# Four changes to a fused graph network kernel: mask ends counted in the sorted layout, list branches in groups, rows added by VectorE, messages split around a sort

### What is the reference?

```python
x = ln(x + gnn0(x, edge_index, edge_attr_16))  # segment_sum(relu([x[dst], ea16] @ W1 + b1) @ W2 + b2, src)
x = ln(x + gnn1(x, edge_index))                # softmax attention over the edges of src, 4 heads
x = ln(x + gnn2(x, src, dst, edge_weight))     # segment_sum(x[dst] * weight, src) @ W
x = ln(x + gnn3(x, edge_attr_32, edge_index))  # relu mlp of (1 + eps) * x + segment_sum(relu(x[src] + ea32), dst)
```

### What does the change do?

`PF` and `QB` were made by 28 scans over the broadcast masks, once for each of the two sorted orders. Now two scans over 128 x 196 tiles and a small matmul make them in the sorted layout, and they are broadcast by DMA as `NS` and `NE` are. GpSimd's branches for the list are nested in groups of seven. In the third layer VectorE adds the turned rows to `D`, which TensorE accumulated before. `AHEAD` goes from 4 to 3, and the other four message blocks follow the list's sort instead of running in its turns. The loads of the second and third dense parts are issued earlier.

```diff
-AHEAD = 4
+AHEAD = 3
-    return b % 2 if b < AHEAD else 0
+    return (b if b < AHEAD else b + 1) % 2
...
-                for m, o in ((0, NS), (1, NE)):
+                for m, o in enumerate((NS, NE, PF, QB)):
                     for c in range(C):
                         sp.dma_start(o[F * c:F * c + F, :],
                                      mask_d[i][m:m + 1, c * J:(c + 1) * J].to_broadcast([F, J])).then_inc(mask_in, 16)
...
+                groups = [(g, g + 7 if g + 7 < nb else nb + 2) for g in range(0, nb, 7)]
+                for g, e in groups:
+                    with pool.If(listed[0] > max(g - 2, 0) * BG * P):
+                        for i in range(g, e):
+                            if i < nb:
+                                with pool.If(listed[0] > i * BG * P):
...
-                for i in range(nb):
-                    with pool.If(listed[0] > i * BG * P):
-                        pool.wait_ge(ss[L][i % 4], 16 * BG * (i // 4 + 1))
+                for g, _ in groups:
+                    with pool.If(listed[0] > g * BG * P):
+                        for i in range(g, g + 7):
+                            with pool.If(listed[0] > i * BG * P):
+                                pool.wait_ge(ss[L][i % 4], 16 * BG * (i // 4 + 1))
...
-            for b in range(AHEAD):
-                rows_apart(b)
+            rows_apart(0)
+            rows_apart(1)
             act.wait_ge(ready, 2)
             edge_in(0)
             for b in range(AHEAD):
                 if b + 1 < AHEAD:
                     edge_in(b + 1)
                 edge_hidden(b)
                 edge_out(b)
+                rows_apart(b + 2)
...
+            def act_sum_ln(b):
+                l, n = b % 2, before["other", 1, b]
+                act.wait_ge(dve_n[l], n.dve + 1)
+                one(nc.scalar.activation(HB[l][:, :], blk(D, b), ACT.Square), l)
+                wait_pe(l, n.pe + 2)
+                one(nc.scalar.activation(HB[l][:, :], ps[l][1][:, 0:W], ACT.Ln, bias=eps_c), l)
+                act.wait_ge(act_n[l], n.act + 2)
+                one(nc.scalar.activation(HB[l][:, :], HB[l][:, :], ACT.Exp, scale=-0.5), l)
...
+            def mask_counts():
+                small_wait()
+                for m in range(2):
+                    r = nc.tensor.matmul(pi[:, m:m + 1], btri[:, m, :], broken[:, m:m + 1], start=True, stop=True)
+                r.then_inc(small_mm, 1)
...
-            begin(1, before["sums", 0])
-            net_sort(2, 16, edges_beside)
+            pe.wait_ge(act_n[1], before["msg", 0, 1].act + 5)
+            net_sort(2, 16)
+            edge_turns(AHEAD)
+            edge_hidden(AHEAD)
             index_tiles((t0, t2), True)
             pe.wait_ge(idx_rdy, 2)
+            for b in range(AHEAD, NB):
+                if b + 1 < NB:
+                    edge_turns(b + 1)
+                if b > AHEAD:
+                    edge_hidden(b)
+                edge_out(b)
...
-            for b in range(NB):
-                pe_ln_rows(b % 2, before["other", 1, b], blk(D, b))
+            def rows_turned(b):
+                l, n = b % 2, before["other", 1, b]
+                if b < 2:
+                    begin(l, n)
+                else:
+                    pe.wait_ge(dve_n[l], before["other", 1, b - 2].dve + 1)
+                pe.wait_ge(ld_n[l], 16 * (n.load + 1))
+                turn_tiles(l, 0, lambda k: RI[l][:, k * P:(k + 1) * P])
+            def squares_mean(b):
+                l, n = b % 2, before["other", 1, b]
+                pe.wait_ge(act_n[l], n.act + 1)
+                mm(ps[l][1], mean[:, :], HB[l][:, :]).then_inc(pe_n[l], 1)
+            rows_turned(0)
+            rows_turned(1)
+            for b in range(NB):
+                squares_mean(b)
+                if b + 2 < NB:
+                    rows_turned(b + 2)
...
+            def mask_ends():
+                v.tensor_tensor_scan(mask8[:, 2, :], mask8[:, 0, :], mask8[:, 0, :], 1.0, ALU.mult, ALU.min)
+                link(v.tensor_tensor_scan(mask8[:, 3, :][:, ::-1], mask8[:, 1, :][:, ::-1], mask8[:, 1, :][:, ::-1], 1.0, ALU.mult, ALU.min))
+                v.tensor_scalar(broken[:, 0:1], mask8[:, 2, 195:196], -1.0, 1.0, ALU.mult, ALU.add)
+                link(v.tensor_scalar(broken[:, 1:2], mask8[:, 3, 0:1], -1.0, 1.0, ALU.mult, ALU.add))
+                small_mms()
+                link(v.tensor_scalar(cy_c, pi[:, 0:2], 0.0, None, ALU.is_equal))
+                v.tensor_scalar(mask8[:, 2, :], mask8[:, 2, :], cy_c[:, 0:1], None, ALU.mult)
+                link(v.tensor_scalar(mask8[:, 3, :], mask8[:, 3, :], cy_c[:, 1:2], None, ALU.mult))
+                dve.sem_inc(mask_rdy, 1)
...
-            read_masks(0)
             r = net_sort(1, 15)
...
-                for b in range(2):
+                masks_read(0)
+                for b in range(AHEAD):
                     edge_sums(b)
...
-                read_masks(1, range(2 * b, 2 * b + 2))
+                if b == 0:
+                    masks_read(1)
...
+            def rows_added(b):
+                l, n = b % 2, before["other", 1, b]
+                dve.wait_ge(pe_n[l], n.pe + 1)
+                one(v.scalar_tensor_tensor(out=blk(D, b), in0=ps[l][0][:, 0:W], scalar=cb_c, in1=blk(D, b),
+                                           op0=ALU.add, op1=ALU.add), l)
+            rows_added(0)
+            rows_added(1)
+            for b in range(NB):
+                l, n = b % 2, before["other", 1, b]
+                dve.wait_ge(act_n[l], n.act + 3)
+                dve.wait_ge(dve_n[l], n.dve + 1)
+                one(v.tensor_tensor(blk(D, b), blk(D, b), HB[l][:, :], ALU.mult), l)
+                dve.wait_ge(act_n[l], before["weights", b].act + 2)
+                dve.wait_ge(dve_n[l], n.dve + 2)
+                link(v.tensor_tensor(blk(T1, b), blk(D, b), blk(T1, b), ALU.mult))
+                if b + 2 < NB:
+                    rows_added(b + 2)
+                scan_block(T1, T1, NS, b, False)
```

More of the change, by code:

```diff
@@ L78 @@
     "mlp": (2, 1, 1, 0, 0), "edge": (5, 5, 0, 0, 0), "score": (1, 1, 0, 0, 0), "score_src": (1, 0, 0, 0, 0), "attend": (8, 1, 4, 0, 0),
-    "spread": (1, 2, 0, 0, 0), "scale": (0, 0, 1, 0, 0), "to_row4": (2, 1, 1, 0, 0), "from_row4": (2, 2, 2, 0, 0), "final": (1, 3, 2, 0, 0),
+    "spread": (1, 2, 0, 0, 0), "ln_sum": (2, 3, 2, 1, 0), "to_row4": (2, 1, 1, 0, 0), "from_row4": (2, 2, 2, 0, 0), "final": (1, 3, 2, 0, 0),
 }
@@ L169, in count_steps @@
         elif L == 1:
[L170 to L174, removed]
+            for b in range(NB):
+                step(b % 2, "ln_sum", "other", 1, b)
         else:
@@ L213, in build @@
         list_d = dram("list", (HALF, 1))
-        mask_d = [dram(f"mask{i}", (2, ROWS), U8) for i in range(2)]
+        mask_d = [dram(f"mask{i}", (4, ROWS), U8) for i in range(2)]
         big = sb("big", [P, 4 * J])
@@ L241, in build @@
         RI, AB, HB, X3 = ([work[:, (2 * t + i) * W:(2 * t + i + 1) * W] for i in range(2)] for t in range(4))
-        mask8 = sb("mask_rows", [P, 98])[:, :].bitcast(U8).rearrange("p (m f) -> p m f", m=2)
+        mask8 = sb("mask_rows", [P, 196])[:, :].bitcast(U8).rearrange("p (m f) -> p m f", m=4)
         a16 = T1[:, J - C * NT * 16:J]
@@ L252, in build @@
         ltri = part(P)
+        btri = part(P).bitcast(BF16).rearrange("p (m q) -> p m q", m=2)
         wA = sb("wA", [P, 2, P])
@@ L276, in build @@
         one_c = cols[:, 13:14]
+        broken = cols[:, 14:15].bitcast(BF16)
         cy_c = cols[:, 28:30]
@@ L636, in updates @@
                 pool.wait_ge(table_out, L + 1)
-                for i in range(nb + 2):
-                    if i < nb:
-                        with pool.If(listed[0] > i * BG * P):
[L640 to L649, removed]
+                groups = [(g, g + 7 if g + 7 < nb else nb + 2) for g in range(0, nb, 7)]
@@ new lines, in updates @@
+                for g, e in groups:
[3 more added lines that the diff above has]
+                                with pool.If(listed[0] > i * BG * P):
+                                    if i >= 4:
+                                        pool.wait_ge(ss[L][i % 4], 16 * BG * (i // 4))
+                                    for m in range(BG):
+                                        picked(G[i % 4][:, m * F:(m + 1) * F], table, frm, i * BG + m, gs[L][i % 4])
+                            if i >= 2:
+                                k = i - 2
+                                with pool.If(listed[0] > k * BG * P):
+                                    pool.wait_ge(gs[L][k % 4], 16 * BG * (k // 4 + 1))
+                                    for m in range(BG):
+                                        scatter(to, at_, k * BG + m, G[k % 4][:, m * F:(m + 1) * F], ss[L][k % 4])
@@ L798, in dense_some @@
                         act.wait_ge(dve_n[l], before["dense", L][l].dve)
-                    for i in range(DL):
-                        i += DENSE[L][0]
```

(45 more changed lines are left out.)

### What does the profiler show before the change?

One profiled execution on the slowest core, in us unless ns is written; L12 is line 12 of the kernel. 1 busy time (PEld: TensorE's weight loads), 2 busy tenths in 40 slices (PEclk: granted clock), 3 DMA queues, 4 the chain that ended last, 5 costly groups with the idle time before them and its releaser, 6 DMA issues.

```text
span 2293.0 us, 13540 instructions
## 1 busy us (share of the span) xinstructions
PE 987.6 (43%) x3702; PEld 581.7 (25%) x3702; DVE 1224.9 (53%) x2391; ACT 519.7 (23%) x905; POOL 1495.0 (65%) x1462
## 2 busy tenths in 40 slices
PE   0101011675435667595755565867663466000000
PEld 0000000332132444243333433544432233000000
DVE  8777988848794842567162643777775521000000
ACT  0100000221013753101552232655441122000000
POOL 7777777777757777102760077677772777777777
PEclk9999999777567999897988786987766788555555
DMA  3841122221121321001111107233320000000000
GB/s 104 296 126 46 50 42 51 39 45 30 24 69 39 102 66 37 2 21 60 25 53 56 56 12 175 85 95 94 91 73 26 10 12 11 12 11 11 11 11 10
DMA packets 129350, 125.63 MB, mean 55 GB/s; under 512 B 79500, under 2 KB 99600, under 8 KB 129016
## 3 DMA queue, kind: packets, MB, share of 16 engines
q0 software_dynamic: 46208, 37.50, 8.1%
q1 hardware_dynamic: 43746, 58.29, 7.7%
q10 hardware_dynamic: 39312, 28.91, 4.1%
HBM read 59.44 MB, written 65.95 MB: 55 GB/s over the span
## 4 chain that ended last, share of the span: by engine, by line
POOL 44%; PE 21%; issue 17%; DVE 11%; ACT 5%; DMA 1%; POOLq 0%; DVEq 0%; ACTq 0%; SPq 0%
POOL big L584 19%; POOL out L594 17%; PE ps L984 12%; POOL work L584 4%; DVE big L1684 3%; POOL work L589 2%; POOL row L594 2%; DVE rest L1524 2%; ACT big L747 1%; PE ps L1055 1%; DVE rest L1525 1%; ACT work L711 1%; PE ps L1050 1%; PE ps L1047 1%; PE ps L1012 1%
## 5 line engine op out<-in xcount | busy, mean ns | idle before, releaser
L589 POOL DMA_INDIRECT work<-table,from x132 | 147.6, 1118 | 326.8 <-issue 182.6
L594 POOL DMA_INDIRECT out<-big,src_end x196 | 202.8, 1035 | 101.7 <-issue 62.1
L584 POOL DMA_INDIRECT big<-in_x,src_id x196 | 206.0, 1051 | 60.8 <-issue 60.8
L594 POOL DMA_INDIRECT out<-big,dst_end x196 | 192.5, 982 | 66.1 <-issue 64.7
L584 POOL DMA_INDIRECT big<-in_x,big x200 | 195.2, 976 | 61.7 <-issue 61.7
L584 POOL DMA_INDIRECT big<-attN,edge_id x196 | 193.1, 985 | 61.5 <-issue 61.5
L1096 PE MATMUL ps<-ident,rest 128*128 128x128 f32 x160 | 48.5, 427 | 367.6 <-DVEq L1517 364.9
L1524 DVE TENSOR_TENSOR rest<-rest 128x128 f32<-128x128 f32 (+1 forms) x510 | 171.7, 337 | 17.6
L1779 DVE SCALAR_TENSOR_TENSOR big<-ps,cols,work 128x896 f32<-128x896 f32 x42 | 48.3, 1150 | 229.0 <-ACT work L716 229.0
L1525 DVE TENSOR_TENSOR rest<-rest 128x128 f32<-128x128 f32 (+1 forms) x510 | 165.4, 324 | 0.0
L584 POOL DMA_INDIRECT big<-row,src_row x112 | 120.6, 1077 | 47.5 <-issue 47.5
(11 more groups left out here) (352 smaller groups left out, 2717.8 us busy)
## 6 DMA issues: line engine op xcount, KB each, us to landing
row<-work SPq DMA_DIRECT2D x7, 1792.0 KB
table<-work SPq DMA_DIRECT2D x21, 448.0 KB, 2.4
rest<-in_x ACTq DMA_DIRECT2D x34, 256.0 KB, 3.2
out<-rest ACTq DMA_DIRECT2D x34, 256.0 KB, 2.1
attN<-big SPq DMA_DIRECT2D x8, 988.8 KB
work<-upd SPq DMA_DIRECT2D x14, 448.0 KB, 3.4
row<-big SPq DMA_DIRECT2D x7, 896.0 KB, 8.0
big<-in_x ACTq DMA_DIRECT2D x15, 256.0 KB, 2.9
```

Of the source, the lines that this page charges most:

```text
L584: nc.gpsimd.indirect_dma_start(out=o, out_offset=None, in_=t, in_offset=bass.IndirectOffsetOnAxis(ap=index[:, m:m + 1], axis=0)).then_inc( ...
L589: nc.gpsimd.indirect_dma_start(out=o, out_offset=None, in_=t, in_offset=bass.IndirectOffsetOnAxis(ap=index[:, m:m + 1], axis=0), bounds_ch ...
L594: nc.gpsimd.indirect_dma_start(out=t, out_offset=bass.IndirectOffsetOnAxis(ap=index[:, m:m + 1], axis=0), in_=i, in_offset=None, bounds_ch ...
```

### How fast was the old version?

| | before |
|---|---|
| median of 3 runs | 2286.86 us (2285.25 to 2291.09) |
| profiled execution | 2294.76 us, span 2293.0 us |
| TensorE / weight load busy | 987.6 us (43%) / 581.7 us (25%) |
| VectorE busy | 1224.9 us (53%) |
| ScalarE busy | 519.7 us (23%) |
| GpSimd busy | 1495.0 us (65%) |
| chain that ended last | GpSimd 44%, TensorE 21%, issue 17%, VectorE 11%, ScalarE 5% |
| mean granted TensorE clock | 0.789 of full speed |

### Faster or slower?

Change in run time: -3.2%.

The changed kernel takes 2214.34 us (median of 4 runs, 2211.89 to 2215.52) against 2288.82 us for the kernel before (4 runs beside it, 2285.25 to 2291.09): ratio 0.9675, 95% interval 0.9657 to 0.9692, 74.5 us faster. The two traces are 79.3 us apart (2293.0 and 2213.7 us); the profiled execution of before, 2294.76 us, was slower than all four of these runs.

The account below looks back on a forecast made before the run. All gains were taken to lie on the path, with GpSimd issuing without pause from the table to the end: 11 + 38 + 3 + 10 + 4.5 = 66.5 us of 2286.9, so 2220 us, range 2198 to 2244.

Parts of the forecast that it names:

- the loop: Third layer's seven blocks, nearly alone in 88.6 us, overlap in two lanes once VectorE adds rows: 50 us, gain 38 us.
- the way to the first table: Up to the first layer's table, where VectorE's sorts set the pace: net gain about 11 us, forward sums near 610.
- the second mask count: On VectorE's way to the backward sums: 6 us lost, counted within the net 11 us.
- early dense loads: Loads of the dense parts issued earlier: save about 3 us.
- the branches: GpSimd's untaken branches after the last list group: 12.2 us, about 2 in groups of seven, gain 10 us.
- the late scans: Four mask scans behind the last gather, in GpSimd's queue to the end: their removal gains 4.5 us.
- The early stretch: Up to the first layer's forward sums: list's sort starts some 23 us earlier, sums end near 610 instead of 627.5.
- the split of the messages: Three blocks before the list's sort, four after: 20.5 us wait and some 13 us of interruptions go, 60 us return.
- The strongest way to a slower kernel: Doubled mask copies crowd 196 row gathers after 1452.1: 1.5 us each instead of 1.08, 82 us lost, about 2302 us.

### Why was the prediction right in size and partly wrong in its steps?

**Measured: 74.5 us faster, 2214.3 us; forecast: 66.5 us, 2220 us in a range of 2198 to 2244.** The main cause is the third layer: its loop over seven blocks fell from 88.6 to 46.9 us, 41.7 of the 79.3 us between the traces. With that loop alone put back the kernel took 2262.6 us, and with the new loop held to one block at a time 2254.6 us, both within 8 us of each other and 40 to 48 us above the changed kernel. So two blocks in work at once make the gain, and not TensorE's lighter load; whether the overlap also needs that load to be lighter, no run shows. I had forecast 50 us for the loop and a gain of 38 us; mechanism and size were right.

**The total is nearer than its parts.** The forecast added 11 us for the way to the first table with the second mask count, 38 for the loop, 3 for early dense loads, 10 for the branches and 4.5 for the late scans. The traces give 12.9, 41.7, nothing, 6.3 and 17.0 us. The late scans were worth 12.5 us more than forecast, the branches and the loads 6.7 us less, and the total is in part right by luck.

**The early stretch.** I forecast that the list's sort would start 23 us earlier, would lose its 20.5 us wait for four message blocks and 13 us of interruptions, and would pay 60 us for the four blocks behind it. The sort ended at 553.0 us, 54.6 earlier: it reached its first turn 27.6 us earlier, waited there 19.2 us less and then ran 7.8 us shorter. So the short scans and the matmul, put at 8 us without a row to go by, cost about 4 us. The forward sums ended at 612.2 (forecast 610, before 627.5). As written, the three gains less 60 us come to a loss of 3.5 us; the 610 also needs the 20.0 us that lay between sort and sums before, which the 60 replace (59.2 measured). But the step that credited the split of the messages with part of this failed. With the messages put back as they were and the new masks kept, the kernel took 2217.1 us, the same within the measurement, and the sums were done at 614.9 us, against 612.2 to 615.9 in the five runs with both. With the 28 early scans put back and the split kept, it took 2243.1 us and the sums were done at 643.3. What the sort saves by not meeting messages it pays behind its end; the gain is that of the scans that are gone.

**The second mask count** on VectorE's way was sized at 6 us. In the trace its instructions run from 640.2 to 642.6 us, and the stretch from the forward sums to the third layer grew by the same 2.4 us; no run leaves it out alone.

**The early dense loads** were to give 3 us and gave nothing. The second dense part issued its fourth load 17.3 us earlier than before (at 1130.0 and at 1147.3), 4 more than the 13 us by which the work ahead of it was early, and TensorE then worked at half its clock through one more piece of it. The windows of before (stretch, its length, busy us of PE, PEld, DVE, ACT, POOL, granted clock as a share of full speed, DMA share, GB/s):

```profile
1159.00:1166.00 7.00, 6.13 (x21) 4.55 (x22) 3.35 (x5) 2.52 (x7) 5.47 (x6) 0.50 0.21 48
1166.00:1173.00 7.00, 4.76 (x24) 2.70 (x23) 5.73 (x9) 4.83 (x12) 5.48 (x6) 0.92 0.16 51
```

and of after, at the same place of the work and one window on:

```profile
1144.00:1151.00 7.00, 5.54 (x22) 4.73 (x22) 2.97 (x5) 3.64 (x10) 5.47 (x5) 0.50 0.20 50
1151.00:1158.00 7.00, 5.45 (x13) 2.53 (x12) 5.03 (x8) 3.05 (x7) 5.54 (x5) 0.50 0.16 49
```

Before, the clock rose from 1.2 to 2.4 GHz after the first turn of matmuls; after, it rose behind the second, some 10 us later in the part. The last stores of that part were issued at 1203.0 and at 1190.0 us, 13.0 apart, so the 4 us were lost again: from the fourth load to the last store the part took 55.8 us before and 60.0 us after. Of the seven traces with the early loads the part took 60.0 us in five and 55.3 us in two, where the clock rose after the first turn: those of the late scans put back and of one block at a time. So the head start is lost wherever the clock rises late; why it does in most of them, no run shows.

**The branches** were sized at 10 us, behind the third layer's list alone. The stage from the list's first gather to the first row gather gained 6.3 us net; the idle time that the untaken branches make fell by 7.6 us in it (12.2 to 4.6 us). But with single branches put back the kernel took 2230.5 us, 16 us more. Some 7 to 10 us of this are the idle time there (14.2 us, against 3.8 to 7.0 with the nest). Most of the rest lies in the second layer, which the forecast left out: its list then ended so late that the third layer's first rows waited 7.6 us for it. Once the rest of the path was shorter, the old branches there were waited for. A part's worth depends on the others: the losses of the five runs with one part put back sum to 119 us, more than the gain.

**The late mask scans** were sized at 4.5 us, the four scans behind the last gather. With them put back alone the kernel took 2237.8 us, 23 us more (17 us between the traces). The step missed that these scans also hold up GpSimd and the dense work: in the changed kernel the stretch of row gathers is 8.8 us shorter than before, and from the last gather to the first put it takes 8.2 us less. Its ground, that GpSimd issues without pause up to the end, was wrong as well: GpSimd waited 39.7 us for the last dense store ahead of its first put, and still 31.5 us after the change. The Trainium skill, page SBUF — State Buffer, section SBUF: two separate sides, says that a VectorE operation with two SBUF inputs and a GpSimd operation that reads SBUF share one port pair, which is locked for a whole instruction. This trace agrees: with the scans put back a gather that started under one took 1.72 us and one without 0.94 us, and each of the 15 that a scan slowed ended 0.74 to 0.76 us after the scan.

**The strongest way to a slower kernel,** row gathers crowded by the doubled mask copies at 1.5 us each, did not come about: they took 1.04 us, less than the 1.08 of before.

### What carries over to other kernels?

When blocks alternate between two lanes but one engine's program order makes each block wait for the one before, look for the order first: 17 us less TensorE work bought at most 8 us of the kernel's time, and two blocks in flight bought 40 us. An operation that leaves VectorE may be worth more on another engine's queue than on its own (17 us where 4.5 were expected), so look at how long GpSimd's issues beside it take, not only at its own duration. And undo the parts of a change one at a time: the split of the messages, which took away a 20 us wait, gave nothing, while the plain removal of scans gave the early gain.

### What did the runs show of the hardware that had not been expected?

- GpSimd's gather issues nearly double when they start under a VectorE scan: 0.94 us alone, 1.72 us under a scan over two uint8 tiles, and 1.82 us under the scan of 896 columns with 2.09 us. With the late scans put back, the 15 slowed ones ended 0.74 to 0.76 us after the scan. The changed kernel still has six of this kind, under its scans of 896 columns, of 1.70 to 2.22 us; its 28 gathers that started under a VectorE reduction took 0.94 to 0.96 us.
- Untaken branches are cheap one by one and not in rows. By the loops' counts 123 branches follow the last list scatter with single branches and 28 with the nest; the idle times of 12.2 us (before), 14.2 us (single branches put back) and 4.6 us (after) give an estimate of 0.08 to 0.10 us for each of the 95 between. The other runs with the nest idled 3.8 to 7.0 us there, which widens the estimate to 0.05 to 0.11 us. The Trainium skill, page Advanced Engine Details and Errata, section Control Flow Timing, puts a compare-and-branch at about 108 ns; the estimate here reaches it at its upper end.
- Work started 4 us earlier can end no earlier if TensorE's clock rises later: the dense part lost its head start, as it took 60.0 us where the clock rose from 1.2 to 2.4 GHz behind its second turn of matmuls, and 55.8 us (before) and 55.3 us where it rose after the first.
